# Evicting the first product's blocks from PSUM: copy of the high half moved from ScalarE to VectorE

### Which function is being tuned?

```python
def _L0_gnn_ref(x, adj, W, b):
    A = (adj != 0).astype(x.dtype)
    hidden = x @ W + b
    deg = jnp.sum(A, axis=0)
    return A @ hidden / deg[:, None]              # the first product
def _L1_gnn_ref(X, A_hat, W):
    XW = mobius_matvec(W, X)                      # X @ W, norms, artanh, tanh
    AXW = weighted_midpoint_lincomb(A_hat, XW)    # A @ (gamma * XW): the second product
    return expmap0(relu(logmap0(AXW)))
x = _layernorm(x + _L0_gnn_ref(x, adj, W0, b0))
x = _layernorm(x + _L1_gnn_ref(x, adj, W1))
```

### Which lines change?

VectorE now waits for a block's tile itself, copies its high half from PSUM to `nodes`, waits for that copy and adds the low half. ScalarE's `store_high` and its calls are gone.

```diff
--- before.py
+++ after.py
@@ -275,12 +275,6 @@
                 else:
                     act.wait_ge(chunk_done, Q * (b + 1))
 
-            def store_high(b):
-                for c in range(C):
-                    t = C * b + c
-                    wait_tile(b, c)
-                    act.activation(nodes[:, t, :], acc[:, c, 0:F], ACT.Copy).then_inc(hi_stored, 1)
-
             def store_x1T(u):
                 act.wait_ge(x1_transposed, u + 1)
                 if u > 1:
@@ -329,8 +323,6 @@
 
             for n in range(RING, CHUNKS - 6):
                 convert(n)
-                if n % Q == 1 and n > Q:
-                    store_high(n // Q - 1)
             warm(ACT.Ln)
             for q in range(4):
                 middle(q, CHUNKS - 6 + q)
@@ -343,7 +335,6 @@
             function(slice(*WEIGHTS[2]), ACT.Tanh, None)
             store_mx(2 * 7 - 1)
             convert(CHUNKS + 1)
-            store_high(Q - 1)
             convert(CHUNKS + 2)
             convert(CHUNKS + 3)
             function(slice(*WEIGHTS[3]), ACT.Tanh, ACT.Ln)
@@ -525,9 +516,14 @@
                                              accum_out=deg_parts[:, C * q + c, b:b + 1])
                 last.then_inc(marked, 1)
 
-            def add_low(b):
+            def evict(b):
                 for c in range(C):
                     t = C * b + c
+                    if c < C - 1:
+                        dve.wait_ge(tile_done, (C - 1) * b + c + 1)
+                    else:
+                        dve.wait_ge(chunk_done, Q * (b + 1))
+                    dve.tensor_copy(nodes[:, t, :], acc[:, c, 0:F]).then_inc(hi_stored, 1)
                     dve.wait_ge(hi_stored, t + 1)
                     dve.tensor_tensor(nodes[:, t, :], acc[:, c, F:2 * F], nodes[:, t, :], ALU.add)\
                         .then_inc(sum_ready, 1)
@@ -660,10 +656,10 @@
             for n in range(6, CHUNKS):
                 mark(n)
                 if n % Q == Q - 1 and n >= 2 * Q - 1 and n < CHUNKS - 1:
-                    add_low(n // Q - 1)
+                    evict(n // Q - 1)
             degrees()
             asked = spreads(0)
-            add_low(Q - 2)
+            evict(Q - 2)
             normalised(0, asked)
             asked = spreads(1)
             for q in range(2, Q - 1):
@@ -683,7 +679,7 @@
             low_features(2)
             weigh(2, m2)
             low_features(3)
-            add_low(Q - 1)
+            evict(Q - 1)
             asked = spreads(Q - 1)
             m3 = mx_lengths(3)
             low_features(4)
```

### Where does the old version spend its time?

One profiled execution on the slowest core, in us unless ns is written; L12 is line 12 of the kernel. 1 busy time (PEld: TensorE's weight loads), 2 busy tenths in 40 slices (PEclk: granted clock), 3 DMA queues, 4 the chain that ended last, 5 costly groups with the idle time before them and its releaser, 6 DMA issues.

```text
span 588.2 us, 9215 instructions
## 1 busy us (share of the span) xinstructions
PE 550.2 (94%) x3392; PEld 493.6 (84%) x3392; DVE 340.6 (58%) x1246; ACT 355.7 (60%) x494; POOL 100.3 (17%) x104
## 2 busy tenths in 40 slices
PE   6999999999999999999999899999999999999930
PEld 5778888888888888778789799999999999999930
DVE  2799985857695959799679430055105420446444
ACT  1655555555555555667774785678557864786731
POOL 2570000000000000133496220012001110112011
PEclk9999999999999999999999899999999999999985
DMA  7969895959794949400025279877876887778710
GB/s 292 419 249 411 317 405 230 416 226 415 294 411 178 404 167 388 184 1 1 2 71 215 99 267 333 270 250 294 287 277 224 313 290 268 267 259 314 282 41 36
DMA packets 22556, 148.04 MB, mean 252 GB/s; under 512 B 2416, under 2 KB 3056, under 8 KB 6128
## 3 DMA queue, kind: packets, MB, share of 16 engines
q1 hardware_dynamic: 22512, 147.47, 66.4%
HBM read 143.26 MB, written 4.19 MB: 251 GB/s over the span
## 4 chain that ended last, share of the span: by engine, by line
PE 77%; DVE 10%; POOL 4%; DMA 4%; issue 3%; ACT 1%; SPq 0%; POOLq 0%; DVEq 0%; ACTq 0%
PE banks L408 35%; PE banks L432 20%; PE banks L434 19%; DMA raw<-in_adj_cols_dram 4%; POOL feats L214 2%; DVE nodes L552 2%; DVE stats L545 2%; DVE nodes L568 1%; PE banks L392 1%; POOL mx_norm L200 1%; PE banks L458 1%; DVE marks L523 1%; DVE moments L548 0%; DVE feats L648 0%; ACT junk L320 0%
## 5 line engine op out<-in xcount | busy, mean ns | idle before, releaser
L432 PE MATMUL banks<-feats,ring 128*128 128x260 f32 x1024 | 245.7, 284 | 0.9 <-DVE nodes L532 0.9
L408 PE MATMUL banks<-feats,ring 128*128 128x512 f32 x1024 | 245.8, 398 | 0.1
L434 PE MATMUL banks<-feats,ring 128*128 128x256 f32 x1024 | 244.8, 281 | 0.0
L408 PEld LDWEIGHTS banks<-feats,ring 128*128 128x128 f32 x1024 | 191.4, 188 | 43.4 <-issue 0.4
L432 PEld LDWEIGHTS banks<-feats,ring 128*128 128x128 f32 x1024 | 193.3, 189 | 1.4 <-issue 1.3
L434 PEld LDWEIGHTS banks<-feats,ring 128*128 128x128 f32 x1024 | 193.4, 189 | 0.1
L270 ACT ACTIVATE ring<-marks 128x2048 fp32r<-128x2048 uint8 x64 | 122.6, 1916 | 90.3 <-PE banks L408 85.9
L523 DVE TENSOR_SCALAR_CACHE_REDUCE marks<-raw 128x512 uint8<-128x512 f32 x256 | 158.7, 683 | 20.2 <-DMA raw<-in_adj_cols_dram 19.9
L270 ACT ACTIVATE ring<-raw 128x2048 fp32r<-128x2048 f32 x64 | 121.6, 1914 | 51.9 <-PE banks L434 50.8
L709 DVE COPY alpha<-wide 128x8 f32<-128x8 f32 (+1 forms) x5 | 0.8, 170 | 97.1 <-ACT junk L313 97.1
L200 POOL TENSOR_TENSOR roots<-spread,exponents 128x8 f32<-128x8 f32 x8 | 13.1, 1643 | 226.4 <-DVEq L502 226.4
(11 more groups left out here) (104 smaller groups left out, 355.6 us busy)
## 6 DMA issues: line engine op xcount, KB each, us to landing
raw<-in_adj_cols_dram SPq DMA_DIRECT2D x128, 1024.0 KB, 5.5
wide<-in_x_cols_dram SPq DMA_DIRECT2D x8, 512.0 KB, 14.2
wide<-in_x_dram SPq DMA_DIRECT2D x4, 1024.0 KB, 7.4
out_dram<-nodes SPq DMA_DIRECT2D x8, 512.0 KB, 7.8
w_sb<-in_w_dram SPq DMA_DIRECT2D x2, 256.0 KB, 4.7
bias_sb<-in_bias_dram SPq DMA_DIRECT2D x1, 128.0 KB, 7.0
```

The costliest lines, as they stand in the source:

```text
L408: last = pe.matmul(acc[:, i, :], ring[:, n % RING, c, i * P:(i + 1) * P], feats[:, C * q + c, 0:2 * F], start=(q == 0 and c == 0), stop=(q ...
L432: pe.matmul(acc[:, i, 0:G], columns, feats[:, t, F:FW], start=(t == 0), stop=False)
L434: last = pe.matmul(acc[:, i, 0:F], columns, feats[:, t, 0:F], start=False, stop=(t == T - 1))
```

### How fast was the old version?

| what | value |
|---|---|
| time, median of 3 (lowest, highest) | 588.35 us (587.45, 588.70) |
| the profiled execution: its own time; its span | 591.34 us; 588.2 us |
| mean granted TensorE clock | 0.98 |
| TensorE (PE) busy | 550.2 us, 94% |
| VectorE (DVE) busy | 340.6 us, 58% |
| ScalarE (ACT) busy | 355.7 us, 60% |
| GpSimd (POOL) busy | 100.3 us, 17% |
| granted clock, 326 to 328 / 330 to 332 / 334 to 336 us | 1.00 / 0.50 / 1.00 |
| TensorE busy, 326 to 328 us | 0.14 us of 2.00 |

### What happened to the run time?

The kernel now needs 0.57% more time.

| what | before | after |
|---|---|---|
| time, median of 7 (lowest, highest) | 588.85 us (587.45, 590.35) | 591.62 us (590.84, 594.84) |
| ratio, 95% interval | | 1.0057 [1.0032, 1.0082] |
| the profiled execution: its own time; its span | 591.34; 588.2 us | 591.62; 589.8 us |
| mean granted clock of the profiled execution | 0.98 | 0.98 |
| VectorE (DVE) busy | 340.6 us | 354.3 us |

The kernel became slower by 0.57%, about 3.3 us. The two profiled executions differ by only 1.6 us of span. The profiled execution of the kernel before took 591.34 us, 2.5 us more than its median of 7; of its time 3.1 us lie outside the span, in that of the changed kernel 1.8 us.

A forecast was written before the change was run, and what follows sets the result against it. The prediction took TensorE to bound the first product, with block 7's eviction chain setting TensorE's later restart. It summed 588.35 + 1.6 to about 590.0 us, the 0.4 us contained in the 1.6; range 588.4 to 591.6 us.

The forecast's parts named there:

- the likeliest case: Whole kernel: slower by over 0.2%, chance 0.64; within 0.2% had 0.30 and faster by over 0.2% had 0.06.
- The first seven blocks cost nothing.: First product, blocks 0 to 6: no cost, as VectorE would wait anyway and ScalarE waits for TensorE.
- A copy takes about 0.4 us on VectorE, so everything behind the last block's eviction is 1.6 us later.: Block 7's eviction: 0.4 us more per tile, so the fourth tile and what follows on VectorE come about 1.6 us later.
- No slack absorbs it before the logarithm, and TensorE restarts 1.6 us later.: From block 7's adds to ScalarE's logarithm and store of transposed rows: no slack, TensorE's wait ends 1.6 us later.
- The way to no slowdown: Behind block 7: GpSimd's steps absorb 1.6 us before the logarithm, or half clock shortens as much; about 588.6 us.
- The half clock behind the stall is worth up to 1.5 us either way, and nothing in the sum.: Behind TensorE's wait for block 7's transposed rows: a longer standstill may lengthen or shift half clock, up to 1.5 us either way.

### Why was the prediction wrong?

The direction was right: slower was the likeliest case. The size was not: 1.6 us (590.0 us) was forecast, and about 3.3 us was measured (588.85 to 591.62 us, ratio 1.0057 [1.0032, 1.0082]).

The main cause is the eviction of the first product's last block. With VectorE making only that block's four copies, the kernel took 591.74 us beside 589.56 us (ratio 1.0044 [1.0027, 1.0062]); with only the other 28 copies moved it took 589.59 us beside 589.56 us (1.0004 [0.9987, 1.0021]). Behind that block TensorE stands idle until ScalarE has stored the block's transposed rows (the stall), and then restarts with their product by the second weights. The block costs time in two ways: the restart comes 1.6 us later, and more half clock follows it. The first is read from the traces; the second follows from the executions' mean clocks and from filling the stall, and its size is known only roughly.

- *The first seven blocks cost nothing.* This held, by the 589.59 us. VectorE waited 18.1 us in all ahead of its 32 copies, and a copy takes 0.42 us there and took 0.38 us on ScalarE. In two of the eight traces the first product did wait once for an eviction: 0.7 us in the kernel before with its stall filled, 1.1 us in the changed kernel with its stores reordered.
- *A copy takes about 0.4 us on VectorE, so everything behind the last block's eviction is 1.6 us later.* This held. A copy takes 422 ns, and the residual behind the eviction moved from 311.67 to 313.28 us.
- *No slack absorbs it before the logarithm, and TensorE restarts 1.6 us later.* This held. The logarithm moved from 326.71 to 328.32 us and TensorE's restart from 328.97 to 330.57 us. The way to no slowdown that I had named, slack at GpSimd or less half clock, did not occur.
- *The half clock behind the stall is worth up to 1.5 us either way, and nothing in the sum.* This is the step that failed: the sum let the half clock cost as much after the change as before. I had read it off one profiled execution of the kernel before, which paid 1.66 us for it, and took that execution for all. But 15 of 47 executions of that kernel had a mean clock of 0.982 or more, which points to no such stretch, and 0 of 14 of the changed kernel. Keeping TensorE busy in the stall, with matmuls that nothing reads, gave the kernel before 1.2 us by the ratio (587.92 beside 588.92 us, 0.9980 [0.9967, 0.9993]). The same in the changed kernel brought its ratio from 1.0057 to 1.0016 [1.0001, 1.0032], 2.4 us. So the half clock cost about 1.2 us before and 2.4 us after, and the term that I had left out of the sum is about +1.2 us. That size is rough: the 1.0057 comes from another series of runs, and with only the last block's copies moved, in the same series as the filled kernel, the half clock cost about 1.6 us (1.0044 less 1.0016). By these intervals alone the difference between before and after is not clear of the noise; that something beyond 1.6 us was added is, since the interval of the whole change is 1.9 to 4.8 us.

The sum from the two kernels with filled stalls: without half clock the change costs 1.0016 / 0.9980, that is 0.36% or 2.1 us, and with it 0.57% or 3.3 us. The traces give 1.6 us for the delay, and executions of the two kernels at the same mean clock (0.980 or 0.981) differ by 1.65 us; with intervals of some 0.15% either way, 1.6 and 2.1 us do not contradict each other, and the 0.5 us between them stays open.

Two things point to why the half clock costs more. It is more frequent, by the counts above; but the mean clock contains other stretches too, and with only the first seven blocks' copies moved, which leaves the stall at 2.8 us, no more than 1 of 12 executions reached 0.982. And it can last longer: in three executions with a stall of 4.2 us it cost 1.7 us twice and 2.3 us once, when TensorE was back at full clock only after 338 us. How often it is the longer one is open. Both traces with a mean clock of 0.979 or less also had half clock near 32 us, where the change does nothing.

### What carries over to other kernels?

Here, work moved onto an engine with idle time was harmless in the steady stage and expensive at a seam between two stages: there, read the chain behind the last block, not the engine's busy share. Where TensorE already stands for some microseconds at a seam, price every added microsecond of stall together with what the clock does behind it, and don't take the stretch of one trace for that of all executions: read the mean clocks of several first. The profiled execution's own time is a poor sign of this: of the 591.34 us before, 3.1 us lay outside the span, where most executions of that kernel had 1.8 us. Here a reordering of ScalarE's work at that seam, with the change still in, took 587.78 us beside 589.56 us; the kernel before with that order was not run.

### What did the runs show of the hardware?

The mean clock of one and the same kernel, the one before, spread from 0.978 to 0.983 over 47 executions: 15 were at 0.982 or more, and 9 of 12 with the stall filled. This suggests that it went through its stall of 2.8 us sometimes without half clock behind it; no trace shows such an execution, as both traces with that stall unfilled lost about 1.66 us to half clock. The granted clock behind the stalls was 1.00 or 0.50 in every stretch that the windows resolve. The Trainium skill, page "TensorE: Matmul & The Clock Gate", section "What's actually happening", has these two levels alone for the clock events that it counts, and the levels here agree. It also says there that the same kernel shows different numbers of slow matmuls at its start from run to run; the traces here show such a spread behind a stall in mid-kernel, with 1.7 and 2.3 us lost behind the same stall of 4.2 us.

The matmuls that filled the stall, 32 of them in 3.98 us, gave the changed kernel back 2.4 us by the ratios above. They did not delay the restart: TensorE still waited 0.35 us behind them for ScalarE's store.
